# One more tile in flight before the first product, weight loads over more buffers, bias in row groups

**Profile.** How to read it: one execution, slowest core, us unless ns; L and a number is a source line. 1 busy time by engine, 2 the same in 40 slices (tenths; PEclk the granted TensorE clock), 3 DMA queues, 4 the chain that set the end, 5 groups by cost and what they waited for, 6 DMA issues and landing times.

```text
span 367.2 us, 6324 instructions
## 1 busy us (share of the span) xinstructions
PE 332.7 (91%) x1633; PEld 214.5 (58%) x1650; DVE 305.8 (83%) x731; ACT 245.9 (67%) x433; POOL 256.0 (70%) x332
## 2 busy tenths in 40 slices
PE   1695865999999999999999999999999999999594
PEld 0573754564747575757666665757474757565242
DVE  4598777498988989898989898989898998978772
ACT  2875872586776858585848585858687786838171
POOL 5610664388796979697969787888879697947310
PEclk9998788799999999999999999999999999999789
DMA  6958882018272727262625354443527272313002
GB/s 171 315 181 241 284 219 101 0 53 150 62 168 60 171 60 171 57 164 65 139 75 125 91 119 91 100 118 93 136 60 169 57 171 60 57 29 60 8 20 57
DMA packets 47587, 41.57 MB, mean 113 GB/s; under 512 B 32009, under 2 KB 32009, under 8 KB 47570
## 3 DMA queue, kind: packets, MB, share of 16 engines
q1 hardware_dynamic: 47570, 41.37, 44.5%
HBM read 29.73 MB, written 4.29 MB: 93 GB/s over the span
## 4 chain that ended last, share of the span: by engine, by line
PE 78%; DVE 7%; POOL 5%; DMA 4%; ACT 3%; issue 2%; SPq 0%; DVEq 0%; POOLq 0%
PE ps_y L497 38%; PE ps_f L546 13%; PE ps_f L562 12%; PE ps_f L550 3%; PE ps_t L508 2%; PE ps_t L468 2%; PE ps_t L479 2%; PE ps_f L700 2%; PE ps_y L640 1%; DMA gq_t<-in_L_ffn_w 1%; POOL prod L920 1%; DMA x_in<-in_x 1%; POOL folded_head L942 1%; DMA g<-in_L_ffn_w 1%; DVE z L1087 1%
## 5 line engine op out<-in xcount | busy, mean ns | idle before, releaser
L497 PE MATMUL ps_y<-prod,band 128*128 128x288 f32 x640 | 170.1, 417 | 1.0 <-DVE z L1087 1.0
L497 PEld LDWEIGHTS ps_y<-prod,band 128*128 128x128 f32 x640 | 120.1, 195 | 31.8 <-issue 2.0
L920 POOL TENSOR_TENSOR prod<-c_ext 128x1024 f32<-128x1024 f32 x31 | 73.3, 2367 | 10.3 <-ACT c_ext L722 10.3
L942 POOL TENSOR_TENSOR folded_head<-folded_head 128x352 f32<-128x352 f32 (+1 forms) x60 | 57.0, 973 | 19.0 <-DVE folded_head L1099 19.0
L546 PE MATMUL ps_f<-w1s,xq_t 128*128 128x512 bf16 x225 | 60.1, 388 | 1.0 <-issue 0.2
L562 PE MATMUL ps_f<-w2s,gq_t 128*128 128x512 bf16 x224 | 50.8, 379 | 0.0
L781 ACT ACTIVATE g<-ps_f,unit 128x512 f32<-128x512 f32 x60 | 41.0, 684 | 10.9 <-PE ps_f L550 9.6
L756 ACT ACTIVATE cent<-x,neg_mean 128x512 f32<-128x512 f32 x15 | 10.8, 722 | 55.1 <-DVE neg_mean L1124 55.1
L1087 DVE TENSOR_TENSOR z<-ps_y,q_ext 128x512 f32<-128x512 f32 x64 | 43.6, 680 | 0.0
L1179 DVE TENSOR_REDUCE gmaxs<-g 128x1 f32<-128x512 f32 x60 | 37.3, 673 | 5.1 <-ACT g L781 5.1
L1081 DVE TENSOR_TENSOR z<-ps_y,q_ext 128x384 f32<-128x384 f32 x64 | 35.2, 550 | 5.9 <-PE ps_y L497 5.7
(11 more groups left out here) (138 smaller groups left out, 482.4 us busy)
## 6 DMA issues: line engine op xcount, KB each, us to landing
band<-kern_reversed SPq DMA_DIRECT2D x32, 256.0 KB, 3.7
c_in<-in_ctx SPq DMA_DIRECT2D x16, 256.0 KB, 3.6
x_in<-in_x SPq DMA_DIRECT2D x16, 256.0 KB, 3.6
g<-in_L_ffn_w SPq DMA_DIRECT2D x8, 512.0 KB, 5.7
x_res<-in_x SPq DMA_DIRECT2D x16, 256.0 KB, 3.4
out<-y_out SPq DMA_DIRECT2D x16, 256.0 KB, 2.9
y_out<-in_L_ffn_w SPq DMA_DIRECT2D x4, 512.0 KB, 5.6
gq_t<-in_L_ffn_w SPq DMA_DIRECT2D x4, 512.0 KB, 6.2
```

The lines of the kernel that those rows point to most:

```text
L497: last = nc.tensor.matmul(ps_y[lb][:, SKIP:NPR], band[p][:, head, at:at + P], prod[p][:, mb, head, SKIP:], start=(mb == 0), stop=(mb == lb))
L920: pe_.tensor_tensor(*products_of(p, half), ALU.mult).then_inc(prod_ready[half], 1)
L942: pe_.tensor_tensor(into, into, other, ALU.add).then_inc(sum_step, 1)
```

**Timings so far.**

| | before |
|---|---|
| median of 3 runs | 368.26 us (367.22 to 369.55) |
| the profiled execution: time / span | 369.04 / 367.2 us |
| TensorE (PE) busy | 332.7 us, 91% |
| VectorE (DVE) busy | 305.8 us, 83% |
| GpSimd (POOL) busy | 256.0 us, 70% |
| ScalarE (ACT) busy | 245.9 us, 67% |
| chain that ended last | PE 78%, DVE 7%, POOL 5%, DMA 4%, ACT 3% |

**Reference program.**

```python
def bit_linear(x, w, b, dim_in):
    x_norm = x / sqrt(mean(x * x) + 1e-6) * dim_in ** -0.5
    scale = 127.0 / clip(max(abs(x_norm)), 1e-5)
    x_q = clip(round(x_norm * scale), -128, 127) / scale
    w_q = sign(w) * mean(abs(w))
    return x_q @ w_q.T + b

def mixer(k, v, q, ssm_kernel, D, head_dim=8):   # (8, 256, 512), 32 heads
    kv = einsum('bhil,bhjl->bijhl', k, v)
    y = causal_convolution(kv, ssm_kernel)       # over l, by FFT
    out = y + kv * D
    return einsum('bijhl,bhil->bjhl', out, q)

x = x + mixer(ctx, ctx, layernorm(x), ssm_kernel, D)
h = gelu(bit_linear(layernorm(x), w1, b1, 512))  # w1: 2048 x 512
x = x + bit_linear(h, w2, b2, 2048)              # w2: 512 x 2048
```

**Patch.** The pipeline gets one more stage: beside the convolution of tile t stand the attention of t-1, the first product of t-2 and the second product of t-3. The first product of a loop tile writes chunks 0 and 1 to the two banks `ps_f` and chunks 2 and 3 to two banks of the convolution, `ps_y[2]` and `ps_y[3]`, with waits both ways. b1 is laid out with chunk n's nine rows at partition 32n, the factors likewise, and the bias matmul of chunk n uses that row group alone; the bias of chunks 1 to 3 now opens the accumulation. The sixteen pieces of weights go through thirteen stages (nine of them new tiles), w1 is placed over the first two iterations, the last four pieces (half of w2) are turned by DMA transposes from a sign in their own stage, and the two means are made apart, that of w2 in iteration 3. The two last tiles have buffers of their own: `cent_last`, `xq_t_last`, `gq_t_last`. In the loop the orders of the engines' queues are rearranged to suit.

```diff
+        stages = [y_out_both[:].rearrange("p a b -> p (a b)"),
+                  gq_t[:].rearrange("p a b -> p (a b)").bitcast(F32),
+                  g[:, 0:2 * L], g[:, 2 * L:4 * L]] + [sb(f"w_stage{i}", [P, 2 * L])[:] for i in range(9)]
+        stage_of = [0, 1, 2, 3, 4, 5, 0, 1, 6, 7, 8, 4, 9, 10, 11, 12]
+        w_stage = [stages[i] for i in stage_of]
...
+            iteration(0, 0, True, False, False, False)
+            iteration(0, 1, True, True, False, False)
+            iteration(1, 0, True, True, True, False)
...
+        def first_bank(p, n):
+            return ps_f[(p + n) % 2][:] if n < 2 else ps_y[n]
...
+            def turn_w2(pairs):
+                for k in pairs:
+                    at, block = k % 2 * 8, (k - W_PAIRS) // 2
+                    sp.wait_ge(w2_signed, k - TURNED + 1)
+                    sp.dma_start_transpose(w2s[:, at:at + 8, block * P:(block + 1) * P],
+                                           w_stage[k][:, 0:L].bitcast(BF16)).then_inc(w2_turned, 16)
...
+                        if not (isinstance(j, int) and t < 3):
+                            pe.wait_ge(g_ready, NCH * (t - 2))
...
+            def multiply_tokens(xq_t, bank, n, start, stop):
+                for kb in range(LB):
+                    last = nc.tensor.matmul(bank, xq_t[:, kb, :], w1s[:, kb, n * L:(n + 1) * L],
+                                            start=(start and kb == 0), stop=(stop and kb == LB - 1))
+                if stop:
+                    last.then_inc(first_ready, 1)
+            def add_bias(xq_t, bank, n, start):
+                rows = slice(n * GROUP, (n + 1) * GROUP)
+                last = nc.tensor.matmul(bank, xq_t[rows, LB, :], bias_rows[rows, :], start=start, stop=not start)
+                if not start:
+                    last.then_inc(first_ready, 1)
+            def first_product(j, p, others, after_output):
                 t = 2 * j + p
                 pe.wait_ge(xq_t_ready, t + 1)
-                for n in chunks:
-                    bank = ps_f[(p + n) % 2]
-                    if n == 0 and others:
-                        pe.wait_ge(g_ready, NCH * t)
-                    if n == 1 and after_output:
-                        pe.wait_ge(y_ready, t - 1)
-                    if n >= 2:
-                        pe.wait_ge(g_ready, NCH * t + n - 1)
-                    for kb in range(LB):
-                        nc.tensor.matmul(bank[:], xq_t[:, kb, :], w1s[:, kb, n * L:(n + 1) * L],
-                                         start=(kb == 0), stop=False)
-                    if n == 0:
-                        pe.wait_ge(factors_t_ready, t + 1)
-                    nc.tensor.matmul(bank[:], xq_t[:, LB, :], bias_rows[:, n * L:(n + 1) * L],
-                                     start=False, stop=True).then_inc(first_ready, 1)
+                if others:
+                    pe.wait_ge(g_ready, NCH * (t - 1) + 2)
+                multiply_tokens(xq_t, first_bank(p, 0), 0, True, False)
+                pe.wait_ge(factors_t_ready, t + 1)
+                if after_output:
+                    pe.wait_ge(y_ready, t - 1)
+                pe.wait_ge(z_ready, LB * (t + 2) + 3)
+                add_bias(xq_t, first_bank(p, 0), 0, False)
+                for n in range(1, NCH):
+                    add_bias(xq_t, first_bank(p, n), n, True)
+                for n in range(1, NCH):
+                    multiply_tokens(xq_t, first_bank(p, n), n, False, True)
+            def first_product_last(j, p, xq_t):
+                t = 2 * j + p
+                pe.wait_ge(xq_t_ready, t + 1)
+                pe.wait_ge(factors_t_ready, t + 1)
+                for n in range(NCH):
+                    if p == 0:
+                        pe.wait_ge(z_ready, LB * TILES - (1 if n >= 2 else 0))
+                        if n >= 2:
+                            pe.wait_ge(g_ready, NCH * (t - 1) + n + 1)
+                    else:
+                        pe.wait_ge(g_ready, NCH * (t - 1) + n + 1)
+                    add_bias(xq_t, ps_y[n], n, True)
+                for n in range(NCH):
+                    multiply_tokens(xq_t, ps_y[n], n, False, True)
...
-                    pe.wait_ge(g_ready, NCH * (t + 1) + 3)
+                    pe.wait_ge(g_ready, NCH * (t + 1) + 1)
...
+                if prepare and start:
+                    turn_c(*nxt)
+                convolve_head(*now, 0, range(2, 4))
+                if start == 0:
+                    turn_c(*nxt)
+                    turn_weights(range(0, 1))
+                if start == 2:
+                    total_weights(0)
+                if attend:
+                    turn_attention(*one)
+                if start == 1:
+                    turn_weights(range(6, 7))
                 convolve_head(*now, 0, range(0, 1))
-                if start == 1:
-                    turn_attention(*one, True)
-                if start < 2:
-                    turn_weights(range(1, 3) if start == 0 else range(12, 14))
+                if start == 0:
+                    turn_weights(range(1, 2))
                 convolve_head(*now, 0, range(1, 2))
                 if start < 2:
-                    turn_weights(range(3, 5) if start == 0 else range(14, 16))
+                    turn_weights(range(2, 3) if start == 0 else range(7, 9))
+                if first:
+                    turn_tokens(*two_, second)
                 convolve_head(*now, 1, range(2, 4))
-                if start == 1:
-                    total_weights()
-                if start == 0:
-                    turn_weights(range(5, 7))
-                if first and start != 1:
-                    turn_tokens(*one, second)
+                if start < 2:
+                    turn_weights(range(3, 4) if start == 0 else range(9, 10))
+                if first:
+                    turn_factors(*two_)
                 convolve_head(*now, 1, range(0, 1))
                 if start == 0:
-                    turn_weights(range(7, 8))
+                    turn_weights(range(4, 5))
                 convolve_head(*now, 1, range(1, 2))
-                if start == 0:
-                    turn_weights(range(8, 10))
-                if start == 1:
-                    turn_tokens(*one, second)
+                if start < 2:
+                    turn_weights(range(5, 6) if start == 0 else range(10, 12))
+                if prepare:
+                    turn_q(*nxt, attend)
+                if start == 2:
+                    pe.wait_ge(pads_set, 5)
+                    pe.wait_ge(bias_in, 16 * NCH)
                 if first:
-                    turn_factors(*one)
-                if prepare:
-                    turn_q(*nxt, first)
-                if start == 1:
-                    pe.wait_ge(pads_set, 5)
-                    pe.wait_ge(bias_in, 48)
-                    pe.wait_ge(w_mean_ready, 1)
-                if first:
-                    first_product(*one, second, second and start != 2)
-                if second and prepare:
-                    second_product(*two_, range(0, KB))
+                    first_product(*two_, second, second and start > 3)
+                if start == 3:
+                    total_weights(1)
+                    pe.wait_ge(w2_turned, 16 * (2 * W_PAIRS - TURNED))
+                if not prepare:
+                    turn_attention(*now)
+                if second:
+                    second_product(*three, range(0, KB))
...
+                turn_tokens(j, 0, True)
+                turn_factors(j, 0)
+                first_product_last(j, 0, xq_t)
+                turn_tokens(j, 1, True, cent_last_ints)
                 turn_factors(j, 1)
-                first_product_last(range(1, 2))
-                pe.wait_ge(factors_t_ready, t + 1)
-                first_bias_last(range(0, 2))
-                for n in range(2, NCH):
-                    first_product_last(range(n, n + 1))
-                    first_bias_last(range(n, n + 1))
+                first_product_last(j, 1, xq_t_last)
+                second_product(j - 1, 1, range(0, KB))
                 turn_g_last(j, 0)
+                second_product_last(j, 0)
+                turn_g_last(j, 1)
+                second_product_last(j, 1)
...
                 if second:
-                    round_g(*two_, 0)
-                if first:
-                    round_tokens(*one)
+                    round_g(*three, 0)
+                    quantise_g(*three, 0, start != 3)
+                if prepare and start != 2:
+                    make_q(*nxt)
                 if second:
-                    quantise_g(*two_, 0, start != 2)
-                    round_g(*two_, 1)
-                    quantise_g(*two_, 1, start != 2)
-                if first:
-                    place_factors(*one, second)
+                    round_g(*three, 1)
+                    quantise_g(*three, 1, start != 3)
+                if start == 3:
+                    sum_weights(range(8, 12))
+                if start != 2:
```

(194 more changed lines are left out.)

444 lines of the change are left out of this document (206 added, 238 removed).

**Outcome.** Change in run time: -0.75%.

The changed kernel takes 365.77 us (median of 19 runs, 364.79 to 366.63) against 368.26 us before (19 runs): ratio 0.9925, 95% interval 0.9905 to 0.9945. It is faster by 0.75%, where 347 us, 5.7% less, had been predicted.

What follows compares the result with a forecast made beforehand. TensorE was taken to bound the kernel nearly everywhere; 368.3 - 9 (bias) - 7 (start) - 5 (end) = 347.3 us. Predicted 347 us, between 337 and 360.

Steps and rivals of the forecast that it cites:

- four bias matmuls in four row groups save about 0.65 us a tile, 9 us: Loop: side by side, three of four 0.216 us bias matmuls vanish, about 10 us over 16 tiles, 9 counted.
- A convolution fills time in which TensorE waits for weights, and 7 us of its idle time come back: Start: later first product, thirteen weight stages and four DMA transposes bring back 7 of 23.8 us idle.
- The first product of the tile before now fills that gap: 5 us, with the clock drop: End: fills TensorE's idle 340.35 to 344.95 us, behind the last tile's layer norm and rounding; 5 us.
- VectorE's 2 us of slack a tile as the way to the slow side: Loop: first product waits for VectorE's multiplication; without bias overlap 13 periods grow 1.3 us, 373 us; slower with 0.06.

Runs made afterwards that it cites:

- both edits of the drain: Changed kernel with the second product moved between the two first products, and VectorE's and TensorE's orders altered in the drain's first part: 358.5 us, ratio to before 0.9737.

**Why the prediction was wrong.**

The kernel gained 0.75% (368.26 to 365.77 us) where a gain of 21 us was forecast, to 347 us. The main cause is the end of the kernel. It was to give 5 us and cost 10.6 us, which is 15.6 of the 18.5 us missed (the end by the profiled executions, the miss by the medians). From the convolution of the last tile to the end it took 44.0 us before and 61.8 after, of which 7.2 us are one first and one second product that the deeper pipeline puts off. The rest is 7.1 us more of idle TensorE and 3.5 us more of busy time, in the main work at a lower clock.

- **TensorE bounds the loop, and four bias matmuls in four row groups save about 0.65 us a tile, 9 us: right, the size a little large.** The period went from 19.35 to 18.71 us (eleven periods, 7.0 us). With all four in the same row group the eleven periods took as long as before, and the time rose by 7.3 us, to 373.1 us. The Trainium skill, "TensorE: Matmul & The Clock Gate", section "Measured speedup vs the span model", gives 3.07 times for four matmuls of 32 rows and 512 columns. This case's traces agree nearly: 0.97 us in one group against 0.33 in four, 2.9 times.
- **A convolution fills time in which TensorE waits for weights, and 7 us of its idle time come back: the size was right by luck, the way was not.** The start gained 7.8 us up to tile 4, with the bias of the first tiles in it. But TensorE's idle time there went from 24.8 to 25.7 us. Its waits for weights did go, from 7.9 to 1.4 us; waits for the attention, for the sum of w2 and for a gelu came in their place, 7.2 us together. What was gained is busy time: a granted clock of 1.00 in place of 0.88 in the first 70 us, cheaper bias, and fewer transposes. How much each gave is an estimate and was not tested. One of the new waits was a true cost: TensorE waits 2.8 us for the mean of w2 and then runs a second product in 5.30 us instead of 3.6; with the four late sums on ScalarE left out tile 4 began 3.1 us sooner.
- **"The first product of the tile before now fills that gap: 5 us, with the clock drop": the step that failed.** It looked at TensorE alone, as a gap with work for it. The gap itself was mis-sized: of the 4.6 us TensorE was idle for 2.9 and ran part of a second product in the rest. That gap did go, but longer waits opened ahead of it, because the work that was to come first wasn't ready. Before, VectorE went from the last attention's result to the last tile's scale (340.35 to 343.83 us) with nothing of another tile between. After, three tiles are open there. Its queue, in order and busy for 16.9 of the 18.9 us from 310.3 to 329.2, holds the last fold, the maxima of tile 13 (the third-last), the norm of tile 15 (the last) and the tokens of tile 14. The tokens of tile 14, which its first product needs, were placed at 327.61 us, 8.5 us after the attention. Moving TensorE's own order to fill the wait for the attention changed nothing (365.76 us; the next wait grew from 3.2 to 7.3 us). Moving VectorE's order too gave 361.25 us. A second hold was a bank: each chunk of the last tile's first product waits for a gelu of the tile before, 2.6 us in three stops; with the ready second product put ahead of it the kernel took 362.95 us. Both together took 358.5 us, 7.3 us under the change, with the same work. In the traces 6.5 us of it lie in the last stretch. So about two thirds of the loss is order and not the amount of work. Of the remaining 4.1 us, 3.0 are idle time of TensorE, the longest wait again for tile 14's tokens; that they too could be ordered away is not shown.
- **VectorE's 2 us of slack a tile as the way to the slow side: it did not happen in the loop.** TensorE is idle there for 0.6 us in eleven periods, as before, and VectorE's busy time a tile fell from 17.4 to 16.5 us. The same thought was right for the end, where it wasn't applied.

The 7.2 us of work put off are no loss by themselves, as the start is shorter by as much; the forecast has no term for them at either end. What it lacked was the question what each engine's queue holds after the last convolution, and with it a term for the waits there.

**What to carry to other kernels.**

One more stage in a software pipeline moves work from the start to the end one to one. It pays only where it fills gaps or keeps the clock up at the start, and it loses by how the drain is ordered, so write down each engine's queue for the drain and see which tile's small steps stand in front of which. A gap on the bounding engine is worth its length only if the work meant for it is released in time: follow the releaser's own queue first. And measure the gap on that engine's own timeline, as a chain of waits leaves out what it does meanwhile. The Trainium skill, "Perfetto Trace Analysis", section "Optimization Strategy", says to find the gaps of the contended engine within a regime of the kernel, and what blocks it there. The account by stretch did that here, and showed 14.8 us gained and 10.6 lost where the total showed 4.2.

**What the runs showed of the hardware.**

- Four bias matmuls of 32 rows in four row groups take 0.33 us together, where one matmul takes 0.216. They start within 0.01 us of each other by the profile, and the wider matmul behind them follows without a wait.
- A small add on VectorE with both operands in SBUF took 1.20 us in the changed kernel (128x96, 317.38 to 318.58 us) while GpSimd ran an add of 1.44 us from 317.03 us; the same add took 0.26 us in the kernel before. The Trainium skill, "SBUF — State Buffer", section "Who interferes with whom", says that a VectorE instruction with two SBUF inputs contends with a GpSimd instruction that reads SBUF, and that the shared port pair is an exclusive lock; the two ends, 318.58 and 318.47 us, agree with that. With both edits of the drain this add took 0.26 us too, but the two adds ahead of it took 2.36 us in place of 1.46 beside the same GpSimd add: the wait had only moved. In the loop, the second fold (128x512) fell from a mean of 0.95 to 0.68 us (150 to 250 us). Before, every other one ran beside GpSimd's sums and took 1.21 us, the others 0.68; after the change none in this stretch does. Over the kernel these folds fell from 28.4 to 21.7 us, part of VectorE's fall from 305.8 to 290.2 us.
- TensorE's granted clock was 0.50, that is 1.2 in place of 2.4 GHz, in parts of each kernel that follow idle gaps: before, from 345 to 351 us, after a gap of 2.91 us; in the changed kernel, from 91 to 93 us, after the wait of 2.79 us, so that 16 matmuls took 5.30 us, and from 330 to 332 us, after one of 3.23 us (a mean of 0.80 from 330 to 345 us); with both edits of the drain, from 323 to 327 us, after one of 2.57 us. With the start's wait at 1.71 us the 16 matmuls took 3.61.
